# Four transformer layers on one core: the score steps of layers one and three as one stream over eight attentions

### What is the reference?

```python
xn = _adaln(x, noise_emb, ln1_w, ln1_b)
q, k, v = jnp.split(xn @ qkv_w.T, 3, axis=-1)
q, k = _rope(q), _rope(k)                      # per head
x = x + _attn(q, k, v) @ sa_out_w.T            # softmax(q k^T / 4) v
xn = _adaln(x, noise_emb, ln2_w, ln2_b)
q, k, v = _rope(xn @ q_w.T), _rope(context @ k_w.T), context @ v_w.T
x = x + _attn(q, k, v) @ ca_out_w.T
xn = _adaln(x, noise_emb, ln3_w, ln3_b)
x = x + gelu(xn @ ffn_w1.T + ffn_b1) @ ffn_w2.T + ffn_b2
```

### What was edited?

In layers one and three the loop over samples is gone. The eight attentions of a layer ("phases", a pair of sample and self or cross attention each) follow one another in the order (0,self) (1,self) (0,cross) (1,cross) (2,self) (3,self) (2,cross) (3,cross), and their 128 score steps are one stream. A step is cut in two halves of two heads. Everything else (projections of the next phase, output projection of the one before, layer norms, FFN) is put in pieces behind the halves of given steps: `p` is the phase, `c` the step in it. Queries, keys and values are held twice. First scores and second scores have two PSUM banks each, and two more (`X`) take all the other work. The FFN's hidden tile is evacuated with its bias only, and one Gelu over all of it follows. Layers two and four keep their order. The diff is cut to the sizes and banks, ScalarE's exponentials, FFN evacuations and loop, and TensorE's scores and order of the pieces; the pieces themselves (projections, transposes, evacuations) hold the operations of before, and VectorE and GpSimd have loops of the same steps and halves.

```diff
+HALF = 8
+PHASES = [(0, 0), (1, 0), (0, 1), (1, 1), (2, 0), (3, 0), (2, 1), (3, 1)]
+NP = len(PHASES)
+SPAN = NT * H // G
+STEPS = NP * SPAN
+GROUPS = NP * H // G
+FFN_AT = {3: 0, 4: 1, 7: 2, 8: 3}
...
         A = [bank(f"A{i}") for i in range(2)]
         O = bank("O")
         OB = [O, A[0]]
-        F = [A[0], A[1], T[1]]
+        F = [S[2], A[1]]
+        X = [T[1], A[0]]
         RAW = [S[0], S[1], S[1], S[2]]
-        TURNED = [S[2], T[0], T[0], O]
         VB = [O, S[0]]
...
+                def exponential(s, r):
+                    i = G * s + r
+                    if s >= 2 and r == 0:
+
+                        act.wait_ge(pv_done.handle, pv_done.before(L, s - 1))
+                    act.wait_ge(second_psum.handle, second_psum.before(L, i + 1))
+                    act.activation(hT[:, i % 8, :], S[i % 2][:, :], ACT.Exp, scale=QSC).then_inc(exp_ready.handle, 1)
...
+                def up_out(f, j):
+
+                    m1 = SCOLS[L]["m1"]
+                    act.wait_ge(hid_psum.handle, hid_psum.at(L, f, j + 1))
+                    act.activation(hid[:, j, :], X[j % 2][:, :], ACT.Identity, bias=SV[:, m1 + j:m1 + j + 1]).then_inc(hid_ready.handle, 1)
+
+                def gelu(f):
+
+                    act.wait_ge(hid_ready.handle, hid_ready.at(L, f, NH))
+                    flat = hid[:, :, :].rearrange("p j n -> p (j n)")
+                    act.activation(flat, flat, {0: ACT.Gelu, 2: ACT.Gelu_apprx_tanh}[L]).then_inc(gelu_ready.handle, 1)
...
+                for u in range(4 - SPAN, STEPS + SPAN + 2):
+                    p, c, s = u // SPAN, u % SPAN, u - AHEAD
+                    for half in range(2):
+                        if 0 <= s < STEPS:
+                            exponential(s, 2 * half)
+                            exponential(s, 2 * half + 1)
+                        if half == 0:
+                            first_half(p, c)
+                        else:
+                            second_half(p, c)
+                    if u >= SPAN // 2 and c % NT == 1 and 0 <= (u - 9) // NT < GROUPS:
+                        sums_out((u - 9) // NT)
...
+                def first_scores(u, j):
+
+                    p, g, t, r = u // SPAN, u // NT % 4, u % NT, (j + 2) % G
+                    i = G * u + j
+                    if i >= 2:
+                        pe.wait_ge(max_ready.handle, max_ready.before(L, i - 1))
                     if t == 0 and j == 0:
-                        pe.wait_ge(q_ready.handle, q_ready.at(L, b, 4 * n + g + 1))
-                        pe.wait_ge(k_ready.handle, k_ready.at(L, b, 4 * n + g + 1))
-                    mm(F[i % 3][:, :], qT[rows(r), g, t * P:(t + 1) * P], kT[rows(r), g, :],
+                        pe.wait_ge(q_ready.handle, q_ready.before(L, 4 * p + g + 1))
+                        pe.wait_ge(k_ready.handle, k_ready.before(L, 4 * p + g + 1))
+                    q, k = qkT[p % 2]
+                    mm(F[i % 2][:, :], q[rows(r), g, t * P:(t + 1) * P], k[rows(r), g, :],
                        start=True, stop=True).then_inc(first_psum.handle, 1)
...
                 def second_scores(s, r):
-                    g, k = s // NT, s % NT
+
+                    p, g, t = s // SPAN, s // NT % 4, s % NT
                     i = G * s + r
-                    if k == 0 and r == 0:
-
-                        pe.wait_ge(mrow_ready.handle, mrow_ready.at(L, b, H // G * n + g + 1))
-                    if i >= NS:
-                        pe.wait_ge(exp_ready.handle, exp_ready.at(L, b, t0 + i - NS + 1))
-                    mm(S[i % NS][:, :], kT[rows(r), g, k * P:(k + 1) * P], qT[rows(r), g, :],
+                    if t == 0 and r == 0:
+
+                        pe.wait_ge(mrow_ready.handle, mrow_ready.before(L, s // NT + 1))
+                    if i >= 2:
+                        pe.wait_ge(exp_ready.handle, exp_ready.before(L, i - 1))
+                    q, k = qkT[p % 2]
+                    mm(S[i % 2][:, :], k[rows(r), g, t * P:(t + 1) * P], q[rows(r), g, :],
                        start=True, stop=True).then_inc(second_psum.handle, 1)
...
+                def first_half(p, c):
+                    if c == 1 and p - 1 in FFN_AT:
+                        down(FFN_AT[p - 1], 0)
+                        down(FFN_AT[p - 1], 1)
+                    if c == 3 and p >= 0:
+                        if p < NP:
+                            staged(p)
+                        if p - 1 in FFN_AT:
+                            ffn_out(FFN_AT[p - 1])
+                        if p < NP and early_ln(L, p):
+                            ln_turn(ln_event(L, p, False))
+                    if c == 5 and L == 0 and p + 1 < NP:
+                        turn(p + 1, k_raw, k_turn, 0)
+                    if c == 10 and p + 1 < NP and not PHASES[p + 1][1]:
+                        next_queries(p + 1)
+                    if c == 11 and L == 0 and p + 1 < NP and not PHASES[p + 1][1]:
+                        turn(p + 1, q_raw, q_turn, 2)
+                    if c == 14 and p in FFN_AT:
+                        up(FFN_AT[p], 2)
+                        up(FFN_AT[p], 3)
+                    if c == 15 and p in FFN_AT:
+                        up(FFN_AT[p], 6)
+                        up(FFN_AT[p], 7)
+
+                def second_half(p, c):
+                    if c == 1 and p - 1 in FFN_AT:
+                        down(FFN_AT[p - 1], 2)
+                        down(FFN_AT[p - 1], 3)
+                    if c == 4 and p + 1 < NP:
+                        next_keys(p + 1)
+                    if c == 5 and p + 1 < NP:
+                        next_values(p + 1)
+                    if c == 7 and p >= 1:
+                        if p + 1 < NP:
+                            pe.wait_ge(v_out.handle, v_out.before(L, 2 * p + 4))
+                        attended(p - 1)
+                    if c == 8 and p >= 1:
+                        project_out(p - 1)
+                    if c == 12 and late_ln(p):
+                        pe.wait_ge(out_read.handle, out_read.before(L, 2 * p))
+                        if p in FFN_AT and p + 1 < NP:
+                            if L:
+                                pe.wait_ge(q_ready.handle, q_ready.before(L, 4 * p + 8))
+                            else:
+                                pe.wait_ge(q_sin.handle, q_sin.before(L, 2 * p + 4))
+                        ln_turn(ln_event(L, p, True))
+                    if c == 13:
+                        if p in FFN_AT:
+                            ln_there(ln_event(L, p, True))
+                            up(FFN_AT[p], 0)
+                            up(FFN_AT[p], 1)
+                        elif 0 < p < NP - 1:
+                            next_queries(p + 1)
+                    if c == 14:
+                        if p in FFN_AT:
+                            up(FFN_AT[p], 4)
+                            up(FFN_AT[p], 5)
+                        elif 0 < p < NP - 1 and L == 0:
+                            turn(p + 1, q_raw, q_turn, 2)
+
+                pe.wait_ge(vz2_ready.handle, vz2_ready.before(L, 2))
+                for u in range(4 - SPAN, STEPS + SPAN + 2):
+                    p, c, s = u // SPAN, u % SPAN, u - AHEAD
+                    for half in range(2):
+                        for j in (2 * half, 2 * half + 1):
+                            if 0 <= s < STEPS:
+                                second_scores(s, j)
+                            if 0 <= u < STEPS:
+                                first_scores(u, j)
+                        if half == 0:
+                            if 0 < u <= STEPS and u % NT == 0:
+                                max_rows(u // NT - 1)
+                            first_half(p, c)
+                        else:
+                            if 0 <= s - 1 < STEPS:
+                                products(s - 1)
+                            if c % NT == 2 and 0 <= (u - 10) // NT < GROUPS:
+                                tokens((u - 10) // NT)
+                            second_half(p, c)
```

More of the change, by code:

```diff
@@ L347, in scale_shift, with early_ln, late_ln, ln_event @@
             return modc[:, 4 * mi + half:4 * mi + half + 1], modc[:, 4 * mi + 2 + half:4 * mi + 3 + half]
+        def early_ln(L, p):
+            if p in (3, 4) or p == 0:
+                return "first"
+            return "context" if L == 2 and p in (1, 2, 5, 6) else None
+        def late_ln(p):
+            return 1 <= p <= NP
+        def ln_event(L, p, late):
+            n = 1
+            for i in range(p + 1):
+                n += early_ln(L, i) is not None
+                if i < p or late:
+                    n += late_ln(i)
+            return n
+        def shift_scale(L, b, mi, half):
+            if mi is None:
+                return None, None
+            return mod[:, b, 4 * mi + half:4 * mi + half + 1], mod[:, b, 4 * mi + 2 + half:4 * mi + 3 + half]
+        def early_target(L, p):
+            if early_ln(L, p) == "first":
+                return xnT, PHASES[p + 1][0], 0
```

(114 more changed lines are left out.)

650 lines of the change are left out of this document (414 added, 236 removed).

### What did one profiled run look like?

One profiled execution on the slowest core, in us unless ns is written; L12 is line 12 of the kernel. 1 busy time (PEld: TensorE's weight loads), 2 busy tenths in 40 slices (PEclk: granted clock), 3 DMA queues, 4 the chain that ended last, 5 costly groups with the idle time before them and its releaser, 6 DMA issues.

```text
span 4224.5 us, 47958 instructions
## 1 busy us (share of the span) xinstructions
PE 3671.5 (87%) x14912; PEld 1748.7 (41%) x14912; DVE 2091.2 (50%) x4625; ACT 1549.1 (37%) x2613; POOL 488.0 (12%) x452
## 2 busy tenths in 40 slices
PE   7888888898899997888788887888988988998898
PEld 3333343333455554334343343463345336325433
DVE  4435444455222222544445444436945964784694
ACT  3334423443211221343334333324623642562462
POOL 1000000000000000000000000002411420340241
PEclk9899899998899998989999898978997998898899
DMA  2000000000200001000000000110000000000000
GB/s 83 6 1 1 6 1 1 6 1 1 91 5 5 5 7 66 1 6 1 6 1 1 6 1 1 43 51 6 1 6 6 1 1 6 6 1 6 1 1 6
DMA packets 11494, 47.36 MB, mean 11 GB/s; under 512 B 1376, under 2 KB 5728, under 8 KB 9568
## 3 DMA queue, kind: packets, MB, share of 16 engines
q1 hardware_dynamic: 10656, 42.00, 2.6%
q0 software_dynamic: 576, 2.10, 0.1%
HBM read 42.00 MB, written 2.10 MB: 10 GB/s over the span
## 4 chain that ended last, share of the span: by engine, by line
PE 74%; DVE 10%; issue 9%; ACT 4%; POOL 1%; DMA 1%; DVEq 0%; ACTq 0%; SPq 0%; POOLq 0%; another core or an unknown queue 0%
PE S L863 12%; PE A L840 7%; PE O L875 6%; PE A L1053 5%; PE S L750 4%; PE S L927 4%; PE T L967 3%; PE T L1018 3%; PE A L1004 3%; PE T L840 2%; DVE tmp L1301 2%; PE T L1063 2%; PE S L924 2%; PE A L1011 2%; PE A L947 2%
## 5 line engine op out<-in xcount | busy, mean ns | idle before, releaser
L863 PE MATMUL S<-stk 32*128 32x512 f32 x2048 | 700.0, 665 | 49.0 <-ACT pT L585 42.0
L585 ACT ACTIVATE pT<-S 128x512 f32<-128x512 f32 x1024 | 558.9, 599 | 498.0 <-PE S L863 496.6
L840 PE MATMUL A<-stk 32*128 32x512 f32 x1376 | 640.3, 686 | 68.3 <-DVE negmax L1274 36.4
L1274 DVE TENSOR_REDUCE negmax<-A 128x1 f32<-128x512 f32 x688 | 458.0, 686 | 323.7 <-PE T L840 188.7
L840 PE MATMUL T<-stk 32*128 32x512 f32 x672 | 405.3, 685 | 12.4 <-DVE negmax L1274 12.4
L863 PEld LDWEIGHTS S<-stk 32*128 32x128 f32 x2048 | 240.1, 194 | 366.7 <-ACT pT L585 290.0
L462 POOL TENSOR_TENSOR pn<-probs 128x512 f32<-128x512 f32 x256 | 325.2, 1270 | 437.6 <-ACT probs L614 437.6
L927 PE MATMUL S<-stk 32*128 32x512 f32 x512 | 311.2, 692 | 18.6 <-ACT stk L539 10.0
L1274 DVE TENSOR_REDUCE negmax<-T 128x1 f32<-128x512 f32 x336 | 230.5, 686 | 117.9 <-PE A L840 93.9
L614 ACT ACTIVATE probs<-tmp,nmax 128x512 f32<-128x512 f32 x256 | 184.8, 722 | 272.0 <-DVE tmp L1301 272.0
L840 PEld LDWEIGHTS A<-stk 32*128 32x128 f32 x1376 | 189.8, 198 | 213.6 <-DVE negmax L1274 100.8
(11 more groups left out here) (209 smaller groups left out, 5046.2 us busy)
## 6 DMA issues: line engine op xcount, KB each, us to landing
W<-in_w SPq DMA_DIRECT2D x4, 2048.0 KB, 12.8
cx<-in_ctxT SPq DMA_DIRECT2D x12, 512.0 KB, 3.9
W<-in_w SPq DMA_DIRECT2D x1, 4358.0 KB, 14.8
W<-in_w SPq DMA_DIRECT2D x1, 3328.0 KB, 16.6
stk<-in_pw SPq DMA_DIRECT2D x2, 1536.0 KB, 6.5
W<-in_w SPq DMA_DIRECT2D x1, 3072.0 KB, 13.6
stk<-in_pw SPq DMA_DIRECT2D x1, 2304.0 KB, 8.8
x_all<-in_x SPq DMA_DIRECT2D x4, 512.0 KB, 14.3
```

What stands on the lines that cost most here:

```text
L585: act.activation(hT[:, i % 8, :], S[i % NS][:, :], ACT.Exp, scale=QSC).then_inc(exp_ready.handle, 1)
L840: mm(F[i % 3][:, :], qT[rows(r), g, t * P:(t + 1) * P], kT[rows(r), g, :], start=True, stop=True).then_inc(first_psum.handle, 1)
L863: mm(S[i % NS][:, :], kT[rows(r), g, k * P:(k + 1) * P], qT[rows(r), g, :], start=True, stop=True).then_inc(second_psum.handle, 1)
L1274: dve.tensor_reduce(negmax[:, g % 2, t, row:row + 1], F[i % 3][:, :], AX.X, ALU.max, negate=True).then_inc(max_ready.handle, 1)
```

### How fast was the old version?

| | |
|---|---|
| time, median of 3 (lowest to highest) | 4213.09 us (4205.99 to 4214.98) |
| the profiled execution | 4226.17 us, span 4224.5 us |
| TensorE busy (PE) | 3671.5 us, 87% |
| VectorE busy (DVE) | 2091.2 us, 50% |
| ScalarE busy (ACT) | 1549.1 us, 37% |
| GpSimd busy (POOL) | 488.0 us, 12% |
| chain that ended last | PE 74%, DVE 10%, issue 9%, ACT 4% |

### What was expected?

TensorE was taken to bound the changed stretches. A layer summed 612 us of steps, plus 320 other work, minus 52 filled waits, plus 60 stalls, plus 20 ends: 960 against 1014, twice 54 less, so 4105 us, between 3960 and 4240.

### What happened to the run time?

Faster: a run takes 4.2% less time than it did.

The kernel after takes 4033.55 us (median; 4028.85 to 4042.66), against 4214.03 us before: 0.9576 of it, 95% interval 0.9552 to 0.9601. That is 180 us less. The profiled execution has a span of 4035.9 us; TensorE's share is almost as before, and the chain still runs through it, with more of ScalarE (9% for 4%) and less of VectorE (8% for 10%) and of "issue" (6% for 9%).

A forecast was written before the change was run, and what follows sets the result against it.

The forecast's parts named there:

- Longer steps: Score steps of layers one and three: two banks each way instead of three make a step 4.6 us, from 3.99.
- No more tails: Layers one and three: 128 full steps and one run-up of five, so the five-step tails, about 19 us each, go.
- Other work: Projections, layer norms, FFN, run-up: 508 us a layer before; then 320, minus 52 filled waits, plus 60 stalls, plus 20 ends.
- layer one's sum: Layer one: 960 us against 1014; layer three was given the same, so twice 54 us, 108 us less.
- the range: Whole kernel's time: between 3960 and 4240 us.
- the figure: Whole kernel's predicted time: 4105 us.
- The way to the other side: Both score loops wait at every filler; stalls 16 us a phase instead of 7.5, layer 1028 us, 4241 in all; slower 0.21.

### Why was the prediction right in direction and size, and where a term of it missed?

**The cause.** The gain of 180 us (4214.0 to 4033.6 us) comes from turning sixteen short runs of score steps, one for each attention, into two long ones, one for each layer, with the other work between the steps. In the kernel after, draining each attention before the next began cost 527 us (4560.5 against 4033.6 us), and doing the other work apart from the steps another 214 us. Against that stands the price of the two PSUM banks that the other work now needs: with two banks instead of three for each kind of scores, and nothing else changed, the kernel before took 4681.9 us instead of 4210.6. Between that kernel and the drained one with its other work apart lie another 93 us (halves, the wide Gelu, no projections in the run-up), which no run parts: 4211 + 471 + 93 - 214 - 527 = 4034 us. The terms belong to this order of steps, since each was measured on top of the one before. Part of the 527 us is the two banks' price again: with three banks the tails had a clock of 1.00, with two it fell in them. What the long runs alone would be worth with three banks was not measured. Both sides are far larger than the 180 us left of them.

**Longer steps: number and mechanism were right.** The forecast was 4.6 us for a bare step (one with no other work in it) in place of 3.99, because with two banks four matmuls instead of six run before the first exponential frees a bank: 1.8 us to the second half of the step, 1.8 us for it, 1.0 us of products. Measured: 4.59 us, in the kernel after and also in the kernel before with nothing changed but the banks. The chain of waits has these three pieces (1.79, 1.80 and 0.99 us), with one wait of 0.7 us for an exponential in the first. The forecast also said that the products, standing in the second half, don't fill that wait. That is so, but moving them to the first half doesn't shorten the step either: a bare step is still 4.59 us, and the wait of 0.7 us stands ahead of the first half instead. VectorE's loop through one bank takes some 4.4 us and comes close, but doesn't end last. The move of the products did gain 68 us (3965.9 us in all), since more of the other work stands in second halves, and it now finds the wait open there: the same projection adds 3.6 us to a step where it follows the products and 2.2 us where it doesn't, in either kernel.

**No more tails.** The forecast counted 128 full steps and one run-up of five in a layer, and no tail. The stream has 123 full steps, five of run-up and five of tail, which is the same 133. It has five tail steps in a layer where the kernel before had forty. What the forecast did not see is how much worse a tail is with two banks: in the kernel after with each attention drained, and in the kernel before with two banks, not 3.85 us a step but 4.3 to 4.4 at the full clock and 7.1 to 7.2 at a granted clock of 0.50, the 1.2 GHz level. Before it fell, TensorE had been busy at the full clock in steps with a wait of 0.7 us in them. It is luck, as far as the forecast goes, that this did not matter: the change leaves hardly any tail. One added matmul in each tail step, whose result nobody reads, brought a tail back to 4.40 us at a clock of 1.00 and, with more in the run-ups, the drained kernel from 4560.5 to 4381.0 us. The stream of full steps of layer one, also with two banks, ran at a clock of 0.96. The Trainium skill, page "TensorE: Matmul & The Clock Gate", section "A second HAM failure mode: psum-queue depth-cycling", tells of another kernel whose cycling through PSUM banks leaves TensorE idle so often for a moment that its clock swings between half and full; this case's trace agrees, with waits of 0.7 us and a clock of 1.00 and 0.50 in tail steps of the same instructions.

**Other work: the term that was mis-sized.** The forecast was that all outside the bare steps would fall by 137 us in a layer, from 508 to 371, and it gave layer three the same. From the first projection to the last update of x, layer one went from 1097 to 1014 us and layer three from 1065 to 963. With bare steps of about 505 us before and 588 after, the rest fell from 592 to 426 us and from 560 to 375: by 166 and 185, not 137. In layer one most of the difference is the size of what was read: the window from 71 to 1085 us left out 42 us ahead of it and 41 behind it, the last layer norm and FFN among them. The forecast's fall is 27%, and 27% of 592 is 160 us (an estimate). For layer three the forecast took layer one's sum. It has no rope and one layer norm more, whose transposes add 1.0 us to an interval between steps, and its clock rose more; how much of its 185 us each of these makes is open. The bare steps cost 83 us more than before and not the 106 forecast, since the run-up's five steps were priced there too. In sum the layers changed by -83 and -102 us where -54 and -54 stood; 4034 us is inside the range and 71 below the figure.

**The way to the other side** was that in-order engines would make every piece of other work stop both score loops, with stalls of 16 us for each attention. Stalls exist: around each wide Gelu ScalarE loads tables twice for 1.28 us and computes for 3.62 us, and the step took 17.7 us, at a clock of 0.81, where the next, with the same FFN matmuls at the full clock, took 12.6. But an interval with a projection in it grew by 2.2 to 3.6 us, where the same matmuls ahead of the first scores took 3.7, so a projection cost its TensorE time and no more.

**The clock, against the kernel before, is the smaller part.** Layer one's mean clock went from 0.92 to 0.93 and layer three's from 0.92 to 0.95. If TensorE had been the limit all along, the time lost to the clock, (1 - clock) x length, fell from 92 to 73 us in layer one and from 90 to 53 us in layer three: at most 19 us of the 83 and 37 of the 102. With three banks the kernel before kept a clock of 1.00 in its tails. The low clock is part of what makes the two-bank form dear unless it is one stream.

What stays open: how much of the 348 us that draining costs even with fillers is tail, run-up, added matmuls and low clock; and what the stream would do with three banks for each kind of scores, which was not tried: of the kernel's eight banks it would leave two for sums, transposes and the other work, which take four now. Products spread over both halves were not tried either.

### What carries over to other kernels?

When a deeper interleave needs PSUM banks, price the loop "matmul, evacuation, next matmul" with the banks that are left, for full steps and for run-ups and tails apart: a loop that is only longer in the middle can be much slower at its ends. Then put the other work where the loop waits: behind a score pair it cost 2.2 us, behind the products 3.6 us for the same projection. And when long matmuls are to fill a wait, look whether they leave one where they stood: here the wait moved with them, a bare step stayed at 4.59 us, and only the other work gained, 68 us.

### What did the runs show of the hardware that was not expected?

In one tail of the drained kernel TensorE's granted clock stayed at 1.00 for three steps (4.40 us each, with a wait of 0.7 us in the second and the third) and was 0.50 in the fifth (7.17 us), with no longer wait in between; in the second and third attention nearly the whole tail ran at the lower one. So the same sparse loop runs at either clock. Adding work shortened it: 240 fp32 matmuls more made the drained kernel 179 us faster (4560.5 to 4381.0 us), and one of them in each wait of 0.7 us left the step at 4.40 us.
